# Two transformer layers on one core: finished rows leave the experts, one program per engine, square roots worked in PSUM, and 32-bit feed-forward products for half of the tokens

## The edit

1. **Experts finish their rows.** A row sent to its expert carries one more number, the reciprocal of its sum of exponentials (`share`, made for each group in the tail; `ROW` grows from 129 to 130). VectorE first makes `ye` = share times second bias plus x3 row (`spread`), adds share times the down product (`add`), makes statistics of the sum, ScalarE takes the square root with its own function, VectorE scales (`normal_rows`), and GpSimd scatters the finished rows straight to the output. Rows that no expert takes are covered by first storing layernorm(x3) of all rows (`plain`); the scatters wait for these stores. The buffer `expert_out`, its load and the pass over all tiles at the end are gone. `ye` has 7 buffers instead of 4.
2. **One program for each engine.** The three parts return a function for each engine, and one block runs them one after the other. The barriers go; semaphores take their place (`judged` before the flag is read, `tail_free` before TensorE uses the banks). SyncE loads the expert rows ahead of reading the flag.
3. **Roots' steps in PSUM.** `half`, `root` and a second reciprocal `over` lie in the PSUM bank whose contents have just been read; the bank is freed by `give_up` when the statistics are through (for `norm 1` and `third`, behind the second set).
4. **32-bit products for groups 2 and 3** (`WIDE = (2, 3)`): x1 and the hidden rows stay in 32 bits, one product instead of two, and VectorE's low halves (`turn_low`, L1300) go for these groups. The ternary weights are widened once by ScalarE.
5. **New tables.** Among others, `project` of group 2 moves from unit 307 to 315 and 316, `count` and `gate` of several groups and GpSimd's `scatter 0` move.

```diff
-ROW = D + 1
-YE = 4
+ROW = D + 2
+YE = 7
-PE_AT = ((292, 294, 296, 298, 299, 301, 302, 303, 304, 304, 305, 305, 318, 318, 322, 353, 353), ...
+PE_AT = ((292, 292, 293, 298, 299, 300, 303, 304, 305, 305, 305, 306, 318, 318, 321, 372, 380), ...
...
-WIDE = ()
+WIDE = (2, 3)
...
-def one_over_deviation(dve, c, t, out, variance, n=4):
-    half, s, q = (work[:, 0:n] for work in t.work)
-    half_eps, bits = (t.root[:, k, 0:n] for k in range(2))
-    c.step(dve.scalar_tensor_tensor(half, variance, 0.5, half_eps, ALU.mult, ALU.add))
+def one_over_deviation(dve, c, t, out, variance, half, s, q):
+    bits = t.root[:, 0:variance.shape[1]]
+    c.step(dve.tensor_scalar(half, variance, 0.5, 0.5 * EPS, ALU.mult, ALU.add))
     c.step(dve.scalar_tensor_tensor(s.bitcast(I32), half.bitcast(I32), 0.5, bits, ALU.mult, ALU.add))
     for _ in range(2):
         c.step(dve.reciprocal(q, s))
         c.step(dve.tensor_tensor(q, q, half, ALU.mult))
         c.step(dve.scalar_tensor_tensor(s, s, 0.5, q, ALU.mult, ALU.add))
-    c.step(dve.reciprocal(out, s))
+    c.mark(dve.reciprocal(out, s))
...
+    half, root, over = place[:, 0:4], place[:, 16:20], place[:, 32:36]
...
+    one_over_deviation(dve, c, t, t.rstd[:, n, s], t.mv[:, n, s, 1], half, root, t.work[:])
+    c.step(dve.reciprocal(over, root))
+    last = dve.scalar_tensor_tensor(t.off[:, n, s], t.mv[:, n, s, 0], -1.0, over, ALU.mult, ALU.mult)
...
+def share(dve, c, t, g):
+    c.step(dve.tensor_reduce(t.total[:], t.ex[:, 4 * g:4 * g + 4, :], AX, ALU.add))
+    dve.reciprocal(t.x3[g][:, :, D + 1], t.total[:]).then_inc(t.shared, 1)
...
+            c.step(dve.tensor_tensor(t.r[g][:], bank(fill).rearrange("p (a n) -> p a n", n=D), x, ALU.add))
+            statistics(dve, c, t, t.r[g], n, g, bank(fill), None if n else t.off_ready)
+            if n == 0:
+                give_up(fill, g, 0)
+        def give_up(fill, g, n):
+            dve.wait_ge(t.off_ready, OFFS.index((g, n)) + 1)
+            dve.sem_inc(t.tail_free[fill.bank], 1)
...
+    def sync(sp):                                  # attention1_general
+        sp.wait_ge(t.scattered, 16 * TILES)
+        fetch(sp, t)
+        sp.wait_ge(t.judged, 1)
         taken = sp.value_load(t.bad[0:1, 0:1], min_val=0, max_val=1)
...
+        def root(e):                               # experts, scalar
+            act.wait_ge(row_var, e + 1)
+            act.activation(t.std_e[:, e:e + 1], t.mv_e[:, e, 1:2], ACT.Sqrt, bias=t.eps[:]).then_inc(row_root, 1)
...
+        def spread(e):                             # experts, vector
+            if e % 4 == 0:
+                dve.wait_ge(t.xe_in[e // 4], 16)
+            if e >= YE:
+                dve.wait_ge(y_sent[e % YE], 16 * (e // YE))
+            c.step(dve.scalar_tensor_tensor(ye[e % YE][:], t.eb2[:, e, :], xe[:, e, D + 1:D + 2], xe[:, e, 0:D],
+                                            ALU.mult, ALU.add))
+        def add(e):
+            y = ye[e % YE][:]
+            dve.wait_ge(down_full, e + 1)
+            dve.scalar_tensor_tensor(y, m.psum[:, 6 + e % 2, 0:D], xe[:, e, D + 1:D + 2], y, ALU.mult, ALU.add)\
+                .then_inc(down_done, 1)
+            dve.wait_ge(down_done, e + 1)
+            c.step(dve.bn_stats(t.stats_e[:, e % 2, :], y))
+            dve.bn_aggr(t.mv_e[:, e, :], t.stats_e[:, e % 2, :]).then_inc(row_var, 1)
+        def normal_rows(e):
+            y = ye[e % YE][:]
+            dve.wait_ge(row_root, e + 1)
+            c.step(dve.reciprocal(t.rstd_e[:, e:e + 1], t.std_e[:, e:e + 1]))
+            dve.tensor_scalar(y, y, t.mv_e[:, e, 0:1], t.rstd_e[:, e:e + 1], ALU.subtract, ALU.mult).then_inc(y_ready, 1)
...
+        spread(0)
+        for e in range(EXPERTS):
+            if e < EXPERTS - 1:
+                spread(e + 1)
+            add(e)
+            if e > 0:
+                normal_rows(e - 1)
+        normal_rows(EXPERTS - 1)
...
+        first, general, last = attention(nc, m, t, ins, sem), attention1_general(nc, m, t, sem), experts(nc, m, t, ins, out, sem)
+        with nc.Block() as block:
+            @block.tensor
+            def _(pe):
+                for part in (first, general, last):
+                    part[0](pe)
...
```

More of the change, by code:

```diff
@@ L418, in __init__ @@
         self.slotu = keep("slotu", [P, TILES], U32)
-        self.gate = keep("gate", [P, TILES])
+        self.total = keep("total", [P, 4])
+        self.eps = keep("eps", [P, 1])
         self.b1 = keep("b1", [P, EXPERTS, FT])
@@ L427, in __init__ @@
         self.off = keep("off", [P, 3, TILES])
-        self.work = [keep(f"work{i}", [P, TILES]) for i in range(3)]
-        self.root = keep("root", [P, 2, TILES])
+        self.work = keep("work", [P, 4])
+        self.root = keep("root", [P, 4])
         self.x = at("x", m.XT, [P, TILES, D])
@@ new lines, in scale, with place_third @@
+        def scale(g, n):
+            act.wait_ge(t.off_ready, OFFS.index((g, n)) + 1)
+            for k in range(4):
+                j = 4 * g + k
+                x = t.x3[g][:, k, 0:D] if n else t.x1[g][:, k, :]
+                last = act.activation(x, x if n else t.r[g][:, k, :], ACT.Identity, scale=t.rstd[:, n, j:j + 1],
+                                      bias=t.off[:, n, j:j + 1])
+            last.then_inc(t.x3_ready[g] if n else t.x1_ready[g], 1)
+        def place_third(g):
+            fill = wait_full(act, "turn3", g)
+            act.activation(t.x3t[g][:], bank(fill), ACT.Copy).then_inc(t.tail_free[fill.bank], 1)
@@ new lines, in third @@
+        def third(g):
+            x = t.x3[g][:, :, 0:D]
+            dve.wait_ge(t.early, 16 * 3)
+            for k in range(4):
+                last = dve.scalar_tensor_tensor(x[:, k, :], t.r[g][:, k, :], t.rstd[:, 1, 4 * g + k:4 * g + k + 1],
+                                                t.pb_b[:], ALU.mult, ALU.add)
+                if k < 3:
+                    c.mark(last)
+            last.then_inc(t.mean_ready, 1)
+            c.wait()
+            dve.wait_ge(t.mean_ready, g + 1)
+            fill = FILLS["down", g, 0]
+            statistics(dve, c, t, x, 2, g, bank(fill), t.off_ready)
+            give_up(fill, g, 2)
@@ new lines, in vector @@
+        dve.memset(m.mixed[0][HD:HD + 1, 1, :], 1.0).then_inc(ones, 1)
+        run(PLAN[-1])
+        for i in range(NU):
+            if i > 1 and UNITS[i - 2].last:
+                invert(UNITS[i - 2])
+            run(PLAN[2 * i])
+            if i + 2 < NU and UNITS[i + 2].rider is not None:
+                place_shift(UNITS[i + 2].rider)
+            run(PLAN[2 * i + 1])
+            if i > 1 and UNITS[i - 2].last:
+                normalise(UNITS[i - 2])
+            tail(i)
+        invert(UNITS[NU - 1])
@@ L1878, in _ @@
-        @block.sync
-        def _(sp):
-            taken = sp.value_load(t.bad[0:1, 0:1], min_val=0, max_val=1)
-            with sp.If(taken):
-                sp.wait_ge(t.scattered, 16 * TILES)
-                clear_rows(sp, t)
-                sp.wait_ge(t.scattered, 2 * 16 * TILES)
+                    pe.wait_ge(dve_done, d0 + 10)
+                    for k in range(TILES):
+                        last = pe.transpose(flat(4)[:, k * P:(k + 1) * P], e[:, k * P:(k + 1) * P], m.ident[:])
@@ L1887, in experts, with sync @@
+    def sync(sp):
+        sp.wait_ge(t.scattered, 16 * TILES)
+        fetch(sp, t)
+        sp.wait_ge(t.judged, 1)
+        taken = sp.value_load(t.bad[0:1, 0:1], min_val=0, max_val=1)
+        with sp.If(taken):
+            enter(sp)
+            clear_rows(sp, t)
+            sp.wait_ge(t.scattered, 2 * 16 * TILES)
+            fetch(sp, t)
+            leave(sp)
+    return tensor, scalar, vector, gpsimd, sync
 def experts(nc, m, t, ins, out, sem):
-    r, back, xe, xet, h, ye = t.er, t.back, t.xe, t.xet, t.h, t.ye
```

2341 lines of the change are left out of this document (1156 added, 1185 removed).

## What the kernel has to compute

```python
x = layernorm(x + attention0(x))     # 16 heads of 64, causal, 2048 x 2048
x = layernorm(x + ffn0(x))           # ternary weights: relu(x Wq1.T + b1) Wq2.T + b2, 512 hidden
x = layernorm(x + attention1(x))     # quantised; its sums round to proj_b unless a check says otherwise
x = layernorm(x + experts(x))        # 16 experts
def experts(x):
    score = softmax(x @ Wg + bg); gate = max(score); idx = argmax(score)
    pos = number of earlier tokens with the same idx;  keep = pos < 128
    buf[idx, pos] = x where keep
    y = relu(buf @ W1[e] + b1[e]) @ W2[e] + b2[e]
    return y[idx, pos] * gate where keep, else 0
```

## Baseline

| | us |
|---|---|
| median of 3 runs | 926.57 (924.73 to 926.93) |
| profiled execution, own time | 924.85 |
| its span | 923.0 |
| busy: PE / DVE / ACT / POOL | 790.1 / 614.6 / 634.3 / 641.9 |
| mean granted TensorE clock | 0.937 of full |

### Its profile

One profiled execution on the slowest core, in us unless ns is written; L12 is line 12 of the kernel. 1 busy time (PEld: TensorE's weight loads), 2 busy tenths in 40 slices (PEclk: granted clock), 3 DMA queues, 4 the chain that ended last, 5 costly groups with the idle time before them and its releaser, 6 DMA issues. The chain is left out here.

```text
span 923.0 us, 25964 instructions
## 1 busy us (share of the span) xinstructions
PE 790.1 (86%) x10829; PEld 516.5 (56%) x10829; DVE 614.6 (67%) x1338; ACT 634.3 (69%) x855; POOL 641.9 (70%) x401
## 2 busy tenths in 40 slices
PE   6778999989999999999999999999989975774590
PEld 3344555556666656665666566666657644542590
DVE  5697777677766767667766667766674749858015
ACT  4356777878888788888888888888876753231351
POOL 5356767878888888798878888898886736116050
PEclk9799999999999999999999999999999977856695
DMA  5222136141214122312322141214320100700353
GB/s 164 59 47 48 30 87 131 31 99 25 48 27 90 25 48 65 64 25 53 71 42 42 37 99 24 48 39 91 98 31 19 14 2 1 224 30 21 82 180 93
DMA packets 91087, 56.59 MB, mean 61 GB/s; under 512 B 39876, under 2 KB 87368, under 8 KB 90838
## 3 DMA queue, kind: packets, MB, share of 16 engines
q1 hardware_dynamic: 89222, 51.87, 24.9%
q0 software_dynamic: 1024, 1.45, 0.5%
q10 hardware_dynamic: 720, 1.57, 0.5%
HBM read 16.51 MB, written 5.26 MB: 24 GB/s over the span
## 5 line engine op out<-in xcount | busy, mean ns | idle before, releaser
L1479 POOL TENSOR_TENSOR prob_lo<-prob,prob_hi 128x1024 f16<-128x1024 f32 (+1 forms) x320 | 583.2, 1842 | 165.2 <-ACT prob L1035 127.0
L1171 DVE TENSOR_REDUCE part_max<-psum 128x2 f32<-128x1024 f32 (+1 forms) x320 | 333.3, 1059 | 87.4 <-PE psum L717 66.5
L1032 ACT ACTIVATE prob_hi<-psum 128x1024 f16<-128x1024 f32 (+1 forms) x320 | 288.5, 902 | 135.4 <-PE psum L765 131.2
L1035 ACT ACTIVATE prob<-psum 128x1024 f32<-128x1024 f32 (+1 forms) x320 | 288.5, 902 | 0.0
L762 PE MATMUL psum<-high 128*128 128x512 f16 (+3 forms) x640 | 225.4, 352 | 29.4 <-DVE part_max L1171 11.2
L788 PE MATMUL psum<-v,prob_hi 128*128 128x65 f16 x2176 | 235.0, 194 | 0.3 <-issue 0.2
L790 PE MATMUL psum<-v,prob_hi 128*128 128x64 f16 x2176 | 233.1, 193 | 0.0
L792 PE MATMUL psum<-v,prob_lo 128*128 128x65 f16 x2176 | 233.1, 195 | 0.0
L788 PEld LDWEIGHTS psum<-v,prob_hi 128*128 128x128 f16 x2176 | 201.0, 98 | 36.6 <-issue 17.1
L765 PE MATMUL psum<-mixed 65*128 65x512 f16 (+3 forms) x640 | 221.4, 351 | 0.0
L790 PEld LDWEIGHTS psum<-v,prob_hi 128*128 128x128 f16 x2176 | 202.0, 98 | 14.4 <-issue 0.6
(11 more groups left out here) (213 smaller groups left out, 920.4 us busy)
## 6 DMA issues: line engine op xcount, KB each, us to landing
high<-kq SPq DMA_DIRECT2D x128, 128.0 KB
mixed<-kq SPq DMA_DIRECT2D x64, 128.0 KB
ew<-in_L_ffn_W SPq DMA_DIRECT2D x32, 256.0 KB, 5.1
expert_rows<-zero SPq DMA_DIRECT2D x1, 1032.0 KB, 8.3
xe<-expert_rows SPq DMA_DIRECT2D x4, 258.0 KB, 4.1
prob<-in_L_attn_x SPq DMA_DIRECT2D x4, 256.0 KB, 5.9
mixed<-shift SPq DMA_DIRECT2D x64, 1.0 KB
expert_out<-zero SPq DMA_DIRECT2D x1, 1024.0 KB, 11.1
```

The costliest lines, as they stand in the source:

```text
L1032: act.activation(m.prob_hi[i % HI_RING][:, 0:u.width], src, ACT.Exp, scale=EXP_SCALE)
L1035: act.activation(m.prob[i % PROB_RING][:, 0:u.width], src, ACT.Exp, scale=EXP_SCALE)\
L1171: last = dve.tensor_reduce(m.part_max[:, g % 2, :, r, c:c + 1], src[:, :, col:col + width], AX, ALU.max)
L1479: pool.tensor_tensor(m.prob_lo[i % LOW_RING][:, c], m.prob[i % PROB_RING][:, c], m.prob_hi[i % HI_RING][:, c], ALU.subtract).then_inc(low, 1)
```

## On the chip

Change in run time: -2.9%.

The changed kernel takes 899.04 us in the median of four runs (895.38 to 902.22), the kernel before beside it 926.17: a ratio of 0.971 (95% interval 0.966 to 0.976). In a later series, beside the first experiments, it took 894.12 (ratio 0.967, 0.964 to 0.969). The forecast was 896, the range 884 to 909. The profiled run of the first comparison (902.22, span 900.0) is the longest of its four; I call it the first trace, and that of the later series, span 891.9, the second.

The account below looks back on a forecast made before the run. Bounds: TensorE waiting for VectorE steps stalled behind GpSimd, then experts paced by TensorE, then a tail without TensorE. Terms 19.0 - 0.5 + 2.9 + 10.2 - 2.1 = 29.5 off 924.85 gave 895.4, said as 896; range 884 to 909.

Parts of the forecast that it names:

- Tail: From the experts' last down product (D) to the end: no load back or final pass; gain 19.0, bounds 17 to 20.
- Experts: Expert rows' load (F) to last down product (D): TensorE's 1.79 us pace stays; loss 0.5, bounds 0 to 4.
- T to F: Group 3's second normalisation (T) to expert rows' load (F): barriers go; net gain 2.9, bounds -1 to 5.
- part 4: Up to the attention's last weighing (Z): roots' steps in PSUM no longer stall behind GpSimd; gain 10.2, bounds 3 to 15.
- Wide products: Last weighing (Z) to group 3's second normalisation (T): 32-bit products of groups 2, 3 lose 2.1; bounds -1 to 8.
- Rival (c): Stalls go, but banks held longer keep TensorE waiting up to the last weighing; gain there 3, total 903; 17 in 100.
- (b): Wide products run at 1.2 GHz throughout and VectorE exceeds 1.79 by 0.1 per expert: 903; 22 in 100.
- Rival (a): ScalarE loads its table twice per expert, for Relu and for the root: 35 more, 931; 4 in 100.
- (d): TensorE hardly waits and keeps its clock; the way to the last weighing gains 15: 888; 17 in 100.
- (e): Steps in PSUM stand still as well and the fetch still waits for the branch: 909; 4 in 100.
- the fetch comes earlier: Sign of being right: SyncE's fetch of expert rows 2 to 3 us behind the last scatter.
- One sign of being wrong: Up products of group 3 over 1.7 us each.

Follow-up runs that it names:

- blocks3: Changed kernel with its three programs again in three blocks, each ended by a barrier of all engines, SyncE still fetching before the flag: 898.55 us, ratio 0.972.
- noplain: Changed kernel without the normalisation and stores of rows that no expert takes: 895.52 us, ratio 0.968.
- beforepsum: Kernel before with only the roots' operands in PSUM and the bank held until they are made, order of steps as before: 939.74 us, ratio 1.014.
- sbuf: Changed kernel with the root's operands back in SBUF, banks held as long, same order: 920.73 us, ratio 0.994.
- warm1: Changed kernel plus 36 products of 248 columns that nothing reads, ahead of group 1's first up product: 892.50 us, ratio 0.965.
- narrow: Changed kernel with groups 2 and 3 back to two halves in 16 bits, order kept: 892.82 us, ratio 0.966.
- warm3: Changed kernel plus products that nothing reads: 44 ahead of group 1's second gate and 20 ahead of the transposes of group 3's rows: 891.34 us, ratio 0.962.
- swap: Changed kernel plus a one-column exponential on ScalarE behind each expert's root, so that the root's table is lost each time: 931.26 us, ratio 1.006.
- warm2: Changed kernel plus 44 products of 256 columns that nothing reads, ahead of group 1's second gate: 896.34 us, ratio 0.969.
- best: Changed kernel with the edits of narrow, warm3 and warm1 together, the last without a start of its own (`start=False`): 884.06 us, ratio 0.955.

## Afterwards

### Why the prediction was right, and where not

The time came within 3 us of the forecast (2 in the second series). The sum of parts was 29.5; the second trace gives 31.1, the first 23.0. To A the program took 92.8 in the profile of before, the shortest of all profiled runs, and 97.0 in the first trace: of the 6.5 us that the first trace falls short, 4.2 are this, and no part of the change. A sum against one execution carries that error, and mine did not allow for it. That the total is so near is in part luck, as the parts' errors offset each other: against the forecast tail and experts fell short by 1.9 and 1.5 in the first trace and T to F gave 2.4 more; in the second, part 4 gave 5.3 more and 3.1 were lost ahead of A.

1. **Tail**, gain 19.0 forecast (17 to 20): 17.1. The mis-sized term is its remainder, 5.5 forecast, 7.4 measured. The last scatter starts 3.5 us behind D (3.1 forecast; three scatters stand in line, not two), SyncE is through with it 2.3 later, and the span ends 1.6 behind that, where I had put 0.3, SyncE's share in the kernel before. There GpSimd's drain was long over; now GpSimd does the last work, and its drain ends the program. In blocks3 drain and tail are shorter by the same 0.8. Why a drain takes 3.1 to 4.6 us stays open. noplain shows that the plain rows' stores have no part in the tail.
2. **Experts**, loss 0.5 (0 to 4): 1.3 in the second trace, 2.0 in the first. Pace and cover were as forecast: VectorE's six operations run in 1.62 where they follow each other, sums 1.79 apart in the steady part (once 2.30 in the first trace). Of the loss the plain pass is some 0.8 (noplain). For the rest two things are late next, which no run separates: TensorE's first transpose comes 5.5 behind F (first trace) and waits for nothing that the profile shows, where before it came with its rows, 3.1 behind F; and the four loads land 3.0 to 5.5 behind their issue, before 3.0 to 4.5. I had the reading of the flag and the branch "behind the loads", at no cost; on the chain of the first trace VectorE too stands 3.7 us between its branch on the flag and the plain pass's first statistics, and the profile shows nothing that it waits for.
3. **T to F**, net gain 2.9 (up to 5): 5.3. Fetch behind the last scatter: 1.2 us instead of 7.0, where I had 2.4. The longer path of VectorE hardly cost anything (T to the end of the last scatter 26.9, before 26.4), where I had put 1.7. blocks3: the barriers are 2.9 to 5 us of the time, but only 0.95 of it ahead of F. The rest of the shorter way to F I put down to fetching ahead of the flag, and so also ahead of the second barrier; that is argued, no run tries it by itself.
4. **Up to Z**, gain 10.2 (3 to 15): counted from A, 9.7 in the first trace and 15.5 in the second. Size right, reason half right. Steps in PSUM do not stand still, normalisations take 8.9 (forecast 9.2 to 11). But I gave the gain to PSUM and counted the banks held longer as a delay of some us; beforepsum and sbuf show that the gain needs both, PSUM and the new order, while the banks are held so long. Rival (c) is true of the old order (28 us of waits for `give_up`), not of the new. That Y came at 761.9 and not at 758 is the 4.2 before A; the wait left in front of Y costs up to 5.9 by the clock (warm1), a term the forecast did not have.
5. **Wide products**, loss 2.1 (-1 to 8): 2.6 to 2.9, and narrow gives 2.7 back. The clock was as feared in (b), but only for the first two up products of group 3; warm3 prices it at 4.1.

Rival (a) did not come, and swap shows its price. (b)'s other half, VectorE over 1.79, did not come either. (d) falls with the waits that stayed. (e) falls with L525 at 0.17 and F 1.2 behind the last scatter.

Of the signs that the prediction named, no step of 128x4 takes above 0.18 us, and the experts go at 1.79. The last weighing ends at 783.4 and 776.4, on either side of its 779; the fetch comes earlier and the end later than it said. One sign of being wrong did come: the first two up products of group 3 took 2.08 us, over its 1.7.

### What to carry to other kernels

An edit that frees an engine by holding a buffer longer can be a loss in the old order of steps and a gain in a new one (14 us lost, 10 to 16 gained here); price the two together, by walking the new order. A wait of TensorE costs its own length and the lower clock behind it: products that nothing reads, in a wait that can't be closed, gave 2 to 6 us at one place here and 4 at another for no data moved, there only once the next wait was filled as well (warm2 alone gave nothing). When a sum is made against one execution, compare the same untouched instruction in both traces first.

### What the runs showed of the hardware

- VectorE and GpSimd: a step with one SBUF operand and PSUM as target took 0.17 beside GpSimd's operation; the same step with SBUF as target up to 1.7 (sbuf, L526), with two SBUF operands up to 2.6. The Trainium skill (SBUF — State Buffer, section "Who interferes with whom") names both cases: two SBUF inputs, and a `tensor_scalar` in a mode of two ports. The runs agree that both stand still; the mode of an operation no trace shows. Its other case, which the prediction feared for the scatters, goes the other way round here: the scatters of results take 0.97 always, and it is VectorE's scaling that stretches beside them, the longest from 882.36 to 882.97 beside a scatter from 881.95 to 882.92 (second trace, ns):

```profile
L2073 DVE TENSOR_SCALAR ye<-ye,mv_e,rstd_e x16: 345/390/611, 861.2 to 886.1; 128x128 f32<-128x128 f32 x16
```

- A product that starts anew in free columns of a bank changed the sums that other products collect in the bank (warm1); added without a start it did not (best). The Trainium skill (PSUM — Partial Sum Buffer, section "The four PSUM rules") says why: a first product clears the written marks of its whole bank. The runs agree.
- A table load takes 1.28 us (swap, 31 times), and ScalarE's idle time beside these loads is 0.2 to 0.3 us in all. The Trainium skill (ScalarE: Activation LUTs, section "Table sets: the hidden batching unit") puts Relu into every set, and the runs agree; of the 2.66 per switch that the prediction quotes from the same page (section "What ACT_TABLE_LOAD costs"), the part beyond the load did not show.
- The first 93 us of the program differ by up to 5.3 us between executions (92.8 to 98.1), as much as T to F gave and more than experts or wide products cost.
